# Gathers of two fields in a block maximum, sent out of range, in a recommendation tower on one core

**Profiler page.** How to read it: one execution, slowest core, us unless ns; L and a number is a source line. 1 busy time by engine, 2 the same in 40 slices (tenths; PEclk the granted TensorE clock), 3 DMA queues, 4 the chain that set the end, 5 groups by cost and what they waited for, 6 DMA issues and landing times.

```text
span 2235.1 us, 26257 instructions
## 1 busy us (share of the span) xinstructions
PE 2104.3 (94%) x9264; PEld 941.8 (42%) x9264; DVE 1018.5 (46%) x1298; ACT 541.1 (24%) x637; POOL 611.7 (27%) x585
## 2 busy tenths in 40 slices
PE   7999999999999986997999799989979999999999
PEld 3444434444444432443444344434434444344443
DVE  8656646646656634564346345534541211212112
ACT  1653312313313311221222122122212112111121
POOL 0013322223233323553443444344321110101001
PEclk9999999999999998998999899989989999999999
DMA  7447677687597788773676476466749531625314
GB/s 322 106 158 227 204 225 213 195 266 204 190 276 214 205 223 261 151 154 87 121 138 122 110 135 129 78 135 129 130 169 228 104 94 40 113 64 103 94 28 94
DMA packets 413621, 348.60 MB, mean 156 GB/s; under 512 B 358816, under 2 KB 359072, under 8 KB 405492
## 3 DMA queue, kind: packets, MB, share of 16 engines
q1 hardware_dynamic: 332020, 168.74, 34.6%
q0 software_dynamic: 76032, 155.34, 24.1%
q10 hardware_dynamic: 5504, 23.63, 2.7%
HBM read 339.05 MB, written 50.42 MB: 174 GB/s over the span
## 4 chain that ended last, share of the span: by engine, by line
PE 63%; DMA 17%; DVE 9%; issue 8%; ACT 1%; POOL 1%; DVEq 0%; POOLq 0%; SPq 0%; ACTq 0%
PE mm L577 56%; DMA side<-in_table,stage 10%; DMA rows<-in_table,stage 5%; PE mm L587 5%; DVE piece L1066 3%; DVE part_max L1066 2%; PE tl L719 1%; DVE few L1066 1%; PE tl L713 1%; DMA Wt<-t_rows,stage 1%; DVE X L1229 1%; DMA X<-in_pair_w 0%; DVE Wt L1200 0%; DMA X<-in_w2ta 0%; DVE Hb L1182 0%
## 5 line engine op out<-in xcount | busy, mean ns | idle before, releaser
L577 PE MATMUL mm<-X,W 128*128 128x512 f16 x6144 | 1341.4, 381 | 93.9 <-issue 40.6
L577 PEld LDWEIGHTS mm<-X,W 128*128 128x128 f16 x6144 | 602.7, 98 | 832.7 <-issue 102.2
L577 PE MATMUL mm<-W,Hb 128*128 128x512 f16 x1536 | 337.7, 382 | 12.2 <-ACT acc L842 8.8
L404 POOL DMA_INDIRECT rows<-in_table,stage x160 | 175.4, 1096 | 547.3 <-DVE X L1146 141.2
L1182 DVE TENSOR_TENSOR Hb<-tmp,Hb 128x512 f16<-128x512 f32 x128 | 88.3, 690 | 445.2 <-ACT tmp L912 340.9
L577 PEld LDWEIGHTS mm<-W,Hb 128*128 128x128 f16 x1536 | 150.6, 98 | 198.0 <-ACT acc L842 10.4
L404 POOL DMA_INDIRECT side<-in_table,stage x128 | 141.4, 1105 | 202.7 <-DVE piece L1066 172.6
L577 PE MATMUL mm<-Hb,Fw 128*128 128x512 f16 x768 | 169.2, 379 | 0.5 <-DVE Hb L1363 0.5
L1200 DVE SCALAR_TENSOR_TENSOR Wt<-side,few,Wt 128x1024 f32<-128x1024 f32 x80 | 102.8, 1285 | 76.9 <-DMA side<-in_table,stage 68.6
L1066 DVE TENSOR_REDUCE piece<-side 128x1 f32<-128x1024 f32 x56 | 68.2, 1218 | 150.2 <-DMA side<-in_table,stage 149.9
L842 ACT ACTIVATE acc<-mm 128x512 f32<-128x512 f32 x64 | 38.2, 597 | 387.6 <-DVE mm L1270 387.6
(11 more groups left out here) (182 smaller groups left out, 1355.6 us busy)
## 6 DMA issues: line engine op xcount, KB each, us to landing
X<-in_pair_w SPq DMA_DIRECT2D x16, 1024.0 KB, 9.9
pair_split<-X SPq DMA_DIRECT2D x16, 1024.0 KB
t_rows<-acc ACTq DMA_DIRECT2D x32, 512.0 KB
W<-pair_split SPq DMA_DIRECT2D x16, 1024.0 KB, 17.4
W<-in_wn SPq DMA_DIRECT2D x2, 4096.0 KB, 18.1
rem_split<-rows SPq DMA_DIRECT2D x12, 512.0 KB
X<-in_w2ta SPq DMA_DIRECT2D x8, 512.0 KB, 10.2
X<-in_w2to SPq DMA_DIRECT2D x8, 512.0 KB, 3.3
```

The lines of the kernel that those rows point to most:

```text
L404: return pool.indirect_dma_start(dst, None, source, bass.IndirectOffsetOnAxis(ap=index, axis=0), bounds_check=bound, oob_is_err=False)
L577: last = pe.matmul(bank, a(pa), b(pb), start=(n == 0), stop=(n == 3 * len(pairs) - 1))
```

**Starting point.**

| what | value |
|---|---|
| time before, median of 3 | 2261.21 us (2254.55 to 2268.57) |
| the profiled execution's own time | 2236.9 us |
| its span | 2235.1 us |
| TensorE (matmul) busy | 2104.3 us, 94% |
| VectorE busy | 1018.5 us, 46% |
| ScalarE busy | 541.1 us, 24% |
| GpSimd busy | 611.7 us, 27% |
| gathers (GpSimd, line 404) in the five groups shown as costliest | 160 + 128 + 48 + 64 + 64, and 16 more into `side`: 480 |
| software DMA queue (the gathers) | 76,032 packets, 155.34 MB |
| all DMA traffic | 348.60 MB |
| issue to landing, DMA into `side`: least, median, most | 1.9, 4.3, 18.4 us |
| DMA share from 180 to 840 us, stretches of 60 us | 0.56 to 0.91 |
| granted TensorE clock over the span | 0.976 |

**Task.**

```python
x_not = jnp.take(field_vectors, not_idx, axis=1)              # (B, 2, H), H = 1024, fields 2 and 3
t = jnp.tanh(jax.nn.relu(x_not @ Wn1 + bn1) @ Wn2 + bn2)
iv = field_vectors.at[:, not_idx, :].set(t)
def pair_fuse(pairs, W1, b1, W2, b2):
    v = jnp.concatenate([jnp.take(iv, pairs[:, 0], axis=1), jnp.take(iv, pairs[:, 1], axis=1)], axis=-1)
    return jax.nn.relu(v @ W1 + b1) @ W2 + b2
and_out = pair_fuse(and_pairs, Wa1, ba1, Wa2, ba2)            # pairs (0, 1) and (2, 3)
or_out = pair_fuse(or_pairs, Wo1, bo1, Wo2, bo2)              # pair (4, 5)
z = (and_out.sum(axis=1) + or_out.sum(axis=1) + jnp.einsum('bfh,f->bh', iv, remaining)) / count
h = jnp.maximum(jnp.concatenate([z, dense_ctx], axis=1) @ W_top1 + b_top1, 0.0)
h = jnp.maximum(h @ W_top2 + b_top2, 0.0)
y = h @ W_top3                                                # (2048, 1)
```

**Modification.** The indices of the block maximum's gathers (`C_ALL`) are masked with `valid`, which at that point is 1 for fields that are in no NOT and 0 for the two NOT fields, so that those two fields' indices become `SKIP`, beyond the table. A gather with such indices leaves its buffer as it was. The two buffers are filled with zeros once, after the last weights were split through them, and the count that lets the first gather start (`seen_done`) is raised there, behind the waits for `bn2` and for the store of the split weights, and no longer at the start of the program. Number and order of the gathers and reductions stay.

```diff
@@ -943,7 +943,6 @@
             dve.sem_inc(tl_freed, 1)
-            dve.sem_inc(seen_done, 1)
             dve.sem_inc(part_done, 1)
@@ -1008,7 +1007,6 @@
             step(V.tensor_copy(idxf[:, :, C_NOT:C_NOT + NOTS], row[:, :, 0:NOTS]))
-            step(V.tensor_copy(idxf[:, :, C_ALL:C_ALL + F], loc))
@@ -1025,6 +1023,7 @@
             step(V.tensor_scalar(valid, notf, -1.0, 1.0, ALU.mult, ALU.add))
+            masked(C_ALL, F, loc, valid)
             step(V.tensor_tensor(valid, valid, rest, ALU.mult))
@@ -1171,10 +1170,14 @@
                 lo_in_place(IN_WT + n, Ts[:, n, :, :])
+            dve.wait_ge(lo_done, IN_WT + KT // 2)
+            for v in seen:
+                step(V.memset(v, 0.0))
             step(V.memset(field_run[:, :], 1.0))
             step(V.memset(col(part_max, X_PREV), 1.0))
             dve.wait_ge(bn2_in, 16)
             dve.wait_ge(wt_out, 16)
+            dve.sem_inc(seen_done, 1)
```

**Predicted.** TensorE was taken as nearly full in the NOT stage, so VectorE's gather waits hardly reach the kernel's end. Stage's end -7, loop -5, start +2 gave -10 us, so 2251 us, between 2236 and 2268.

**After the run.** The edit saved 0.56% of the run time.

| | before | after |
|---|---|---|
| median of 20 runs each | 2247.17 us (2239.61 to 2268.57) | 2237.55 us (2223.64 to 2258.78) |
| ratio | | 0.9944, 95% interval 0.9922 to 0.9966 |
| profiled execution: time, span | 2236.9, 2235.1 us | 2239.04, 2237.2 us |
| software DMA queue | 76,032 packets, 155.34 MB | 76,032 packets, 138.58 MB |

The account below looks back on a forecast made before the run.

Parts of the forecast that it names:

- The level: Whole kernel: 2251 us expected, inside the earlier kernel's spread of 2254.55 to 2268.57 us; chance 0.71 for within 1%.
- The difference: Whole kernel: the sum -7 - 5 + 2 = -10 us against the kernel before.
- The end of the stage: NOT stage's end: last reductions and last take, so TensorE's start at 856.67 us, move up about 7 us.
- The start: First gather waits for the split weights' store; its reduction moves from 161.96 to about 166 us, TensorE may lose 2 us.
- The loop: NOT stage, 150 to 800 us: 5 us less of TensorE's waits, 12.2 us of them for ScalarE's evictions behind VectorE.
- rival of 2270 us: Later start costs all 5 us, earlier gathers collide with the loop's transposes, tail returns nothing; no chance of its own given.
- No gain from traffic: Whole kernel's DMA traffic: 16 MB of 349 MB go; no time was credited for it.

**Why the prediction was near in its difference and wrong in its level and in its terms.**

The main cause of the measured gain, 0.9944 of the time before, is that a gather whose rows are all out of range lands in about 2 us in place of about 5, so that VectorE, which serves TensorE in one fixed order, comes earlier to what stands behind its reductions. With the masked indices and the first gather released early as before, VectorE's waits for these gathers from 150 to 800 us fell from 188.2 to 169.5 us, TensorE idled for 2.5 us of 500 and not 13.9, and the ratio was 0.9964 (0.9932 to 0.9995). The shifted start alone gave 0.999 (0.9964 to 1.0015). With the same number of rows skipped, but spread over all gathers, the kernel took 1.0006 of the time before, so the saved bytes alone did not do it. How the gain divides between the stage's loop and its end the timed runs do not settle.

Each trace is cut here at the first DMA transpose of the NOT stage's loop, at that of its seventh half block, and at TensorE's first matmul of the AND stage; the loop is the six half blocks between the first two. All columns but the last are of one profiled execution, and the first four add up to its span.

| kernel | up to the first transpose | loop | last half block | AND stage to the end | TensorE's wait before the AND stage | ratio |
|---|---|---|---|---|---|---|
| before | 181.7 us | 515.3 us | 159.7 us | 1378.4 us | 23.7 us | 1 |
| the later start alone | 185.0 us | 510.3 us | 161.7 us | 1378.6 us | 24.2 us | 0.999 |
| a quarter of each gather skipped | 184.4 us | 526.6 us, two slow half blocks | 161.6 us | 1383.6 us | 21.1 us | 1.0006 |
| 4 gathers at the end skipped | 183.8 us | 513.4 us | 157.6 us | 1381.3 us | 18.6 us | 0.9978 |
| 28 gathers ahead of them skipped | 183.7 us | 523.2 us, one long landing | 166.2 us | 1381.0 us | 25.2 us | 1.0004 |
| the change (all 32) | 183.6 us | 514.6 us, one long landing | 158.7 us | 1380.3 us | 18.5 us | 0.9944 |
| the change without the later start | 180.5 us | 498.8 us | 159.1 us | 1380.6 us | 18.5 us | 0.9964 |
| all 128 gathers skipped | 181.2 us | 535.6 us, long landings | 137.1 us | 1381.6 us | 3.4 us | 0.993 |

- **The level: the step that failed first.** The forecast was 2251 us: 10 us under a median of three runs, 2261.21 us. Twenty runs of the kernel before have a median of 2247.17 us, so the base was 14 us too high, and the number meant as a gain stood above the kernel before. It was also called inside the spread, while the gain is clear of noise. The range held 2237.55 us only near its edge at 2236. The profiled execution, 2236.9 us, had stood beside the three runs as a sign that their median was high.
- **The difference: near, in part by luck.** Minus 10 us was forecast; the medians give minus 9.6, all runs minus 10.4, the ratio minus 12.6. But the terms that made up the 10 us are not those of the traces, as the next points show.
- **The end of the stage: minus 7 us forecast, minus 1 to minus 4 us seen.** Right in direction, too large. TensorE's wait before the AND stage falls by 5.2 us, is long again (25.2 us) when only the last four gathers are in range, and falls again (18.6 us) when only these four are skipped. But a shorter wait is not all gain: part of it moved some 40 us ahead, where TensorE waited 5.21 us before and 8.37 us in the changed kernel, for a maximum behind the load of a pair weight. The whole last half block is 1.0 us shorter with the change, 0.6 us without the later start, and 4.1 us shorter with four gathers skipped than with the later start alone.
- **The start: plus 2 us forecast, plus 2 to 3 us.** The first transpose of the loop is at 180.49 to 181.66 us in the three kernels that release the first gather early, and at 183.56 to 184.95 us in those six that release it late and still gather rows. The timed runs do not resolve it.
- **The loop: minus 5 us forecast; the wrong mechanism.** It was taken as a part of 12 us of TensorE's waits that would shrink evenly. Without a long landing the loop gives more: 498.8 us against 510.3 and 515.3 us without skipping, though in the fastest of that kernel's twelve runs. With a landing of 20 to 33 us beside slow transposes it gives that back: two half blocks that held one took 97.2 and 109.9 us in place of 83, that is 14 and 27 us more, the lower clock after it included. The forecast had a collision of gathers and transposes in the loop, but only in its rival of 2270 us, as something that would undo the gain altogether. That the collision does not need the gather's own bytes is shown by the kernel with all eight fields skipped: a gather of no rows was reduced over 20 us after its issue, the loop took 535.6 us.
- **Behind the stage: nothing forecast, plus 2 to 3 us seen.** The code from the AND stage on is the same in all these kernels. It took 1378.4 and 1378.6 us in the two traces that skip no row and 1380.3 to 1381.6 us in the five that skip whole gathers. The cause stays open, and one execution of each kernel does not show that the change makes it.
- **What remains on the average is an estimate.** Plus 2 us for the start, minus 4 for the end, minus 6 for the loop lies within all five intervals, in us of about 2246 (the change minus 17.5 to minus 7.6, without the later start minus 15.3 to minus 1.1, the start alone minus 8.1 to plus 3.4, 28 gathers minus 6.1 to plus 7.9, 4 gathers minus 10.1 to 0), and so do other splits. By it, of the 11.5 to 16.5 us that the loop can give about half or more is given back. With the 28 gathers skipped alone no gain was measured, so the loop's average share is not shown.
- **What the transposes cost.** With the 32 DMA transposes that feed the NOT stage replaced by plain copies (the rows then lie in the wrong layout) the kernel without the change takes 2216.19 us, its six runs within 4.1 us of each other; its loop is 10.8 us and its last half block 10.5 us shorter. The change on top of that gains nothing (2221.06 us): the last half block is still 5.8 us shorter, but the start is 2.9 us later, the loop 2.4 us longer (506.9 against 504.5 us) and the rest behind the stage 6.8 us longer. Landings of the block maximum's gathers stay at or under 11.3 us in both. That the long landings need the transposes fits this, on one trace of each kernel.
- **No gain from traffic: right as far as shown.** The forecast put no price on the 16 MB, and with the rows spread over all gathers they brought none, though slow transposes in that kernel's trace could hide a small one.

Open: what makes one gather in many take 20 to 33 us. It happens while transposes are under way and these slow down too; whether the order of issue starts it was not tried. That skipping makes it more frequent rests on one profile per kernel and on the spread of the run times: median less lowest is 7.6 to 11.6 us for the kernel before in its four sessions, 7.4 with the start alone, 8.5 with 4 skipped, 11.9 with a quarter of each gather skipped, 13.9 with the change, 16.6 with 28 skipped, 20.4 without the later start, 24.9 with all skipped.

**What to carry to other kernels.**

An index out of range shortens a gather's landing, not only its bytes, and it can pay where an engine that serves the critical one takes the result in a fixed order; find such places by the wait in front of each consumer. But count a shorter wait as a gain only when the whole stretch around it is shorter too: here a wait fell by 5.2 us and its half block by 1.0 us. An engine freed in this way meets the DMA queues at other moments, so look at the whole spread of the run times and at the longest landing, not at one profile. Take the base of a forecast from enough runs: three gave a median 14 us above that of twenty, more than the change was worth. And before small waits are shaved one by one, ask what they all run beside: here one class of transfers, the NOT stage's transposes, held more (1.3% against plain copies) than the change gained (0.56%).

**What the runs showed of the hardware that was not expected.**

- A gather with every row out of range still sends its 128 packets (76,032 before and after). With all eight fields skipped its landing into `rows` took 2.1 us at the least, 2.3 at the median and 19.5 at the most.
- During a long landing in the changed kernel (380 to 385 us) the DMA share was 1.34 at 58 GB/s; in a like place of the changed kernel without its later start, from 366 to 376 us, 311 GB/s moved at a share of 1.12:

```profile
366.00:376.00 10.00, 10.00 (x48) 4.51 (x47) 2.63 (x3) 0.60 (x1) 1.93 (x3) 1.00 1.12 311
```

- The replaced transposes were not slow by themselves. From 190 to 690 us, in the kernel before, first with transposes and then with plain copies in pieces of 256 B (issues, median us to landing):

```profile
X<-Wt SPq DMA_TRANSPOSE x23, 10.3
```

```profile
X<-Wt SPq DMA_DIRECT2D x23, 512.0 KB, 14.1
```

The Trainium skill, "Advanced Engine Details and Errata", X-Bar Transpose (TRN2), says that transposes by DMA are as fast as regular DMAs. By the landing the trace agrees, the transposes are even sooner done; but the kernel with the slower plain copies was 1.3% faster and its run times lay within 4.1 us, so the landing time of a transfer alone does not tell what it does to those beside it.
